# Layer 1 of edges: the third residual product before the own-row product, and the attribute products on two row halves of TensorE

### Which function is being tuned?

```python
def _L1_gnn_ref(x, feature1, feature2, edge_index, batch, ...):   # feature1: E x 54, feature2: E x 18
    src, dst = edge_index[0], edge_index[1]
    x = _swish(x @ lin_W.T + lin_b)
    f1 = feature1 @ f1_W1.T @ f1_W2.T
    f2 = feature2 @ f2_W1.T @ f2_W2.T
    agg1 = segment_sum(f1 * x[src], dst, n)
    h1 = _swish((agg1 @ conv1_rel_W.T + conv1_rel_b + x @ conv1_root_W.T) @ lin1_W.T + lin1_b)
    agg2 = segment_sum(f2 * x[src], dst, n)
    h2 = _swish((agg2 @ conv2_rel_W.T + conv2_rel_b + x @ conv2_root_W.T) @ lin2_W.T + lin2_b)
    h = concatenate([h1, h2], axis=1) @ cat_W.T + cat_b + x
    for i in range(3):
        h = _swish(h @ lins_W[i].T + lins_b[i]) + h
    ...                                                          # graph norm over all nodes, final product
```

### What does the change do?

The attributes of 18 columns move to partitions 64 to 81 of the same ring slot, so each block's attributes arrive by two DMAs instead of one, and the weights follow (`FW1` on partitions 0 to 53, `FW2` on 64 to 127, zero from 82 on; rows 64 to 127 of the ring slots are cleared once at setup). The two attribute products become eight of 128 columns, which alternate between partitions 0 to 53 and 64 to 127. In the turn of `edges1`, the third residual product and its activation stand before the own rows' product and its activation.

```diff
@@ -15,6 +15,7 @@
 BLK = G * P
 F54, F18 = 54, 18
 FA = F54 + F18
+F18_AT = 64
 MID = 64
 SKIP = 1 << 17
 PENALTY = 3.0e38
@@ -229,7 +230,7 @@
             ident=sb("ident", [P, P]), eps=sb("eps", [P, 2]), ones=sb("ones", [1, P]), half=sb("minus_half", [P, 32]),
             w0=sb("w0", [P, 2, H]), wsum=sb("w0_sum", [P, H]), wneg=sb("w0_neg", [P, H]), b0=sb("b0_row", [P, H]),
             lin=sb("lin", [P, H]), A1=sb("A1", [P, H]), R1=sb("R1", [P, H]), A2=sb("A2", [P, H]), R2=sb("R2", [P, H]),
-            FW1=sb("FW1", [FA, H]), FW2=sb("FW2", [FA, H]), cat=sb("cat", [P, 2, H]), lins=sb("lins", [P, 3, H]),
+            FW1=sb("FW1", [F54, H]), FW2=sb("FW2", [P, H]), cat=sb("cat", [P, 2, H]), lins=sb("lins", [P, 3, H]),
             fin=sb("fin", [P, H]), finb=sb("fin_b_row", [P, H]),
             cols=sb("cols", [P, 16]), w2=sb("w2", [P, H]), b2=sb("b2_row", [P, H]), w3=sb("w3", [P, H]),
             b3=sb("b3_row", [P, H]), g3=sb("gamma_row", [P, H]), be3=sb("beta_row", [P, H]),
@@ -290,14 +291,14 @@
         KC = W // 4
         cnt_t = sb("cnt_tiles", [KC, 4, P])
         rownum = sb("row_numbers", [P, RPP], I32)
-        f1w1, f2w1 = sb("f1w1", [MID, FA]), sb("f2w1", [MID, FA])
+        f1w1, f2w1 = sb("f1w1", [MID, F54]), sb("f2w1", [MID, P])
         f1w2, f2w2 = sb("f1w2", [MID, H]), sb("f2w2", [MID, H])
         rel1, root1, rel2, root2 = (sb(n, [P, H]) for n in ("rel1", "root1", "rel2", "root2"))
         lin1, lin2 = sb("lin1", [P, H]), sb("lin2", [P, H])
         d_st, d_sd, d_mv, d_rs = sb("d_st", [P, 3, 6]), sb("d_sd", [P, 1]), first["d_mv"], first["d_rs"]
         fin0, finb0 = sb("fin_raw", [P, H]), sb("fin_b_raw", [P, H])
         ps_w = ctx.enter_context(nc.psum_tensor("ps_w", [P, 4, H], F32))
-        ps_f = ctx.enter_context(nc.psum_tensor("ps_f", [FA, 2, H], F32))
+        ps_f = ctx.enter_context(nc.psum_tensor("ps_f", [P, 2, H], F32))
         ps_b = ctx.enter_context(nc.psum_tensor("ps_b", [P, 2], F32))
         ps_k = ctx.enter_context(nc.psum_tensor("ps_links", [1, 2, P], F32))
         ps_c = ctx.enter_context(nc.psum_tensor("ps_carry", [P, 1], F32))
@@ -382,9 +383,9 @@
         def _(act):
             for d, v in loads[:len(READ_FIRST)]:
                 act.dma_start(d, v).then_inc(first_loaded, DMA)
-            act.wait_ge(pads_cleared, 2)
-            act.dma_start(f1w1[:, 0:F54], a["L1_gnn_f1_W1"]).then_inc(pad_weights, DMA)
-            act.dma_start(f2w1[:, F54:FA], a["L1_gnn_f2_W1"]).then_inc(pad_weights, DMA)
+            act.wait_ge(pads_cleared, 1)
+            act.dma_start(f1w1[:, :], a["L1_gnn_f1_W1"]).then_inc(pad_weights, DMA)
+            act.dma_start(f2w1[:, F18_AT:F18_AT + F18], a["L1_gnn_f2_W1"]).then_inc(pad_weights, DMA)
             for d, v in loads[len(READ_FIRST):]:
                 act.dma_start(d, v).then_inc(weights_loaded, DMA)
             act.wait_ge(chain, 2)
@@ -397,7 +398,6 @@
 
         @block.gpsimd
         def _(pool):
-            nc.gpsimd.memset(f1w1[:, :], 0.0).then_inc(pads_cleared, 1)
             nc.gpsimd.memset(f2w1[:, :], 0.0).then_inc(pads_cleared, 1)
             nc.gpsimd.memset(s["ident"][:, :], 0.0).then_inc(consts, 1)
             nc.gpsimd.memset(s["eps"][:, 0:1], LN_EPS).then_inc(consts, 1)
@@ -444,6 +444,7 @@
         def _(dve):
             nc.vector.memset(ones[:, :], 1.0).then_inc(shift_clear, 1)
             nc.vector.memset(shifted[:, :], 1.0).then_inc(shift_clear, 1)
+            nc.vector.memset(ring["own"][F18_AT:P, 0:4], 0.0)
             dve.wait_ge(mask_loaded, 2 * DMA)
             nc.vector.tensor_tensor(cont[:, :], dst_r[:, :], prv_r[:, :], ALU.is_equal).then_inc(masks, 1)
             dve.wait_ge(masks, 1)
@@ -579,8 +580,10 @@
                     sp.dma_start(e_v[e], oe[:, e % 2]).then_inc(e_saved[e % 2], DMA)
                 if t == NB:
                     for b in range(4):
-                        sp.dma_start(ring["own"][0:FA, b].rearrange("p j f -> p (j f)"),
-                                     a["edge_attr_T"][:, b * BLK:(b + 1) * BLK]).then_inc(to_edges1["ea_in"][b], DMA)
+                        for at, lo, hi in ((0, 0, F54), (F18_AT, F54, FA)):
+                            sp.dma_start(ring["own"][at:at + hi - lo, b].rearrange("p j f -> p (j f)"),
+                                         a["edge_attr_T"][lo:hi, b * BLK:(b + 1) * BLK]).then_inc(
+                                             to_edges1["ea_in"][b], DMA)
                         sp.dma_start(ring["cont"][:, b, :],
                                      tab["cont"][:, b * BLK:(b + 1) * BLK].broadcast_to([P, BLK])).then_inc(
                                          to_edges1["cont_in"][b], DMA)
@@ -967,7 +970,7 @@
             return s["cols"][:, c:c + 1]
 
         rows, own = ring["rows"][:, 0:4], ring["rows"][:, 4:8]
-        ea = ring["own"][0:FA, 0:4].rearrange("p b j f -> p b (j f)")
+        ea = ring["own"]
         cont, ends = ring["cont"], sb("q_ends", [P, 4, BLK], BF16)
         xT, xs, oT, xx = sb("q_xT", [P, 2, BLK]), sb("q_xs", [P, 2, BLK]), sb("q_oT", [P, 2, BLK]), sb("q_xx", [P, 2, BLK])
         m1, m2 = sb("q_m1", [P, BLK]), sb("q_m2", [P, BLK])
@@ -1024,7 +1027,9 @@
                     sp.wait_ge(turned, turned_before(t - 4) + 2)
                     sp.dma_start(own[:, t % 4], own_v[t]).then_inc(own_in[t % 4], DMA)
                     after(sp, f_ready, t - 3)
-                    sp.dma_start(ea[:, t % 4, :], a["edge_attr_T"][:, t * BLK:(t + 1) * BLK]).then_inc(ea_in[t % 4], DMA)
+                    for at, lo, hi in ((0, 0, F54), (F18_AT, F54, FA)):
+                        sp.dma_start(ea[at:at + hi - lo, t % 4].rearrange("p j f -> p (j f)"),
+                                     a["edge_attr_T"][lo:hi, t * BLK:(t + 1) * BLK]).then_inc(ea_in[t % 4], DMA)
                     after(sp, scanned2, t - 3)
                     sp.dma_start(cont[:, t % 4, :],
                                  tab["cont"][:, t * BLK:(t + 1) * BLK].broadcast_to([P, BLK])).then_inc(cont_in[t % 4], DMA)
@@ -1117,11 +1122,13 @@
                     nc.tensor.matmul(flat(bank_u2), s["A2"][:, :], run2[:, n.of(2), :],
                                      start=False, stop=True).then_inc(u_done2, 1)
                 if t.live(EB):
-                    pe.wait_ge(ea_in[t.of(4)], landed(4, t))
+                    pe.wait_ge(ea_in[t.of(4)], landed(4, t, 2))
                     after(pe, mul2, t.b)
-                    nc.tensor.matmul(flat(bank_f1), s["FW1"][:, :], ea[:, t.of(4), :], start=True, stop=True)
-                    nc.tensor.matmul(flat(bank_f2), s["FW2"][:, :], ea[:, t.of(4), :],
-                                     start=True, stop=True).then_inc(f_ready, 1)
+                    for j in range(G):
+                        nc.tensor.matmul(bank_f1[:, j, :], s["FW1"][:, :], ea[0:F54, t.of(4), j, :], start=True, stop=True)
+                        i = nc.tensor.matmul(bank_f2[:, j, :], s["FW2"][F18_AT:P, :], ea[F18_AT:P, t.of(4), j, :],
+                                             start=True, stop=True)
+                    i.then_inc(f_ready, 1)
                 n = t.back(1)
                 if n.live(EB):
                     pe.wait_ge(h1_ready, n.b + 1)
@@ -1186,13 +1193,13 @@
                 if n.live(EB):
                     act.wait_ge(u_done2, n.b + 1)
                     nc.scalar.activation(h2[:, n.of(2), :], flat(bank_u2), ACT.Silu, bias=col(B2)).then_inc(h2_ready, 1)
+                n = t.back(2)
+                if n.live(EB):
+                    residual(2, n)
                 if t.live(EB):
                     act.wait_ge(lined_o, t.b + 1)
                     after(act, r0_ready, t.b - 1)
                     nc.scalar.activation(xx[:, t.of(2), :], flat(bank_l), ACT.Silu, bias=col(LIN_B)).then_inc(active_o, 1)
-                n = t.back(2)
-                if n.live(EB):
-                    residual(2, n)
                 if t.fixed and t.b == MASK_AT:
                     act.wait_ge(turned, before + 3)
                     nc.scalar.activation(mask16[:, 0:4, :], bank_t[0:MC, 0:4, :], ACT.Copy).then_inc(copied, 1)
```

More of the change, by code:

```diff
@@ L262, in build @@
                         for m in ("x_in", "xs_in", "xd_in", "pen_in")}
-            setup(nc, a, tab, s, first, arrivals, EB, NB)
+            setup(nc, a, tab, s, first, arrivals, ring, EB, NB)
             nodes01(nc, a, tab, s, first, arrivals, ring, to_edges1, NB, EB)
@@ L268, in build, with setup @@
         edges3(nc, tab, s, out, NB, EB)
-def setup(nc, a, tab, s, first, arrivals, EB, NB):
+def setup(nc, a, tab, s, first, arrivals, ring, EB, NB):
     with ExitStack() as ctx:
@@ L432, in _ @@
             nc.tensor.matmul(ps_w[:, 3, :], root2[:, :], lin2[:, :], start=True, stop=True)
-            nc.tensor.matmul(ps_f[:, 0, :], f1w1[:, :], f1w2[:, :], start=True, stop=True)
+            nc.tensor.matmul(ps_f[0:F54, 0, :], f1w1[:, :], f1w2[:, :], start=True, stop=True)
             nc.tensor.matmul(ps_f[:, 1, :], f2w1[:, :], f2w2[:, :], start=True, stop=True)
@@ L480, in _ @@
```

(12 more changed lines are left out.)

### What does the profiler show before the change?

How to read it: one execution, slowest core, us unless ns; L and a number is a source line. 1 busy time by engine, 2 the same in 40 slices (tenths; PEclk the granted TensorE clock), 3 DMA queues, 4 the chain that set the end, 5 groups by cost and what they waited for, 6 DMA issues and landing times. The chain is left out here.

```text
span 6539.7 us, 83389 instructions
## 1 busy us (share of the span) xinstructions
PE 5030.3 (77%) x20419; PEld 3029.4 (46%) x20419; DVE 4073.6 (62%) x7765; ACT 3384.3 (52%) x8245; POOL 4153.7 (64%) x4026
## 2 busy tenths in 40 slices
PE   6888888888888886999999989999968863232332
PEld 4544545555544443444444447677646642121221
DVE  4555554555555543777777779999956655454555
ACT  4656565666656553444444447777735442232333
POOL 5655555556555555666666628888866646767766
PEclk9999999999999998999999999999965565555555
DMA  3332333333333322455555559999955542222222
GB/s 101 110 95 97 98 97 102 100 101 104 96 102 95 103 92 79 155 151 156 157 154 155 154 185 380 380 393 385 376 153 156 158 122 78 73 72 72 74 74 62
DMA packets 471013, 955.82 MB, mean 146 GB/s; under 512 B 118094, under 2 KB 187770, under 8 KB 470808
## 3 DMA queue, kind: packets, MB, share of 16 engines
q1 hardware_dynamic: 365448, 802.80, 36.5%
q0 software_dynamic: 100352, 149.23, 8.8%
q10 hardware_dynamic: 5008, 1.60, 0.1%
HBM read 571.40 MB, written 387.38 MB: 147 GB/s over the span
## 5 line engine op out<-in xcount | busy, mean ns | idle before, releaser
L146 POOL DMA_INDIRECT ring_rows<-t_rows,home_cols x784 | 780.9, 996 | 570.9 <-PE q_ps L186 237.6
L829 DVE TENSOR_TENSOR p_r<-p_s,p_r 128x512 f32<-128x512 f32 x588 | 402.6, 687 | 568.7 <-ACT p_s L762 383.5
L649 POOL TENSOR_TENSOR p_rs<-p_guard,minus_half 128x12 f32<-128x12 f32 (+2 forms) x99 | 240.2, 2426 | 684.9 <-DVE p_guard L897 684.9
L762 ACT ACTIVATE p_s<-p_ps,cols 128x512 f32<-128x512 f32 x588 | 403.6, 686 | 446.7 <-remote 182.3
L153 POOL DMA_INDIRECT out<-u_res,scatter_cols x392 | 406.0, 1036 | 244.8 <-issue 129.6
L146 POOL DMA_INDIRECT u_rows<-t_rows,home_cols x392 | 396.9, 1013 | 165.1 <-issue 118.3
L639 POOL DMA_INDIRECT home<-edge_row_cols,scatter_cols x392 | 397.1, 1013 | 129.9 <-issue 119.2
L146 POOL DMA_INDIRECT p_xd<-in_x,dst_cols x392 | 403.5, 1029 | 108.6 <-issue 108.6
L146 POOL DMA_INDIRECT p_xs<-in_x,src_cols x392 | 393.6, 1004 | 123.5 <-issue 118.7
L1067 POOL DMA_INDIRECT home_cols<-home,src_cols x380 | 381.5, 1004 | 115.8 <-issue 115.8
L1886 PE MATMUL u_ps_o<-w,u_run 128*128 128x128 f32 x784 | 211.0, 420 | 234.3 <-issue 232.4
(11 more groups left out here) (289 smaller groups left out, 14185.4 us busy)
## 6 DMA issues: line engine op xcount, KB each, us to landing
p_x<-in_x SPq DMA_DIRECT2D x98, 512.0 KB
t_rows<-p_o SPq DMA_DIRECT2D x98, 512.0 KB
hT<-p_r SPq DMA_DIRECT2D x98, 512.0 KB
q_hn<-hT SPq DMA_DIRECT2D x98, 512.0 KB
r_h<-hT SPq DMA_DIRECT2D x98, 512.0 KB
r_x<-t_rows SPq DMA_DIRECT2D x98, 512.0 KB
t_rows<-r_y SPq DMA_DIRECT2D x98, 512.0 KB
t_rows<-r_x SPq DMA_DIRECT2D x98, 512.0 KB
```

Of the source, the lines that this page charges most:

```text
L146: nc.gpsimd.indirect_dma_start(out=rows[:, j, :], out_offset=None, in_=table, in_offset=bass.IndirectOffsetOnAxis(ap=idx[:, j:j + 1], axis ...
L649: nc.gpsimd.tensor_tensor(rs[:, q.of(2), lo:hi], guard[:, q.of(2), lo:hi], s["half"][:, lo:hi], ALU.pow).then_inc(rooted, 1)
L762: nc.scalar.activation(act_out[i][:, :], flat(bank_r), ACT.Silu, bias=col(LS0 + i)).then_inc(r_act[i], 1)
L829: nc.vector.tensor_tensor(hs[i + 1][:, n.of(4 if i == 2 else 2), :], act_out[i][:, :], hs[i][:, n.of(2), :], ALU.add).then_inc(r_added[i], 1)
```

### How fast was the old version?

| what | value |
|---|---|
| median of three runs | 6557.02 us (6554.19 to 6563.4) |
| profiled execution, time | 6541.45 us |
| profiled execution, span | 6539.7 us |
| mean granted TensorE clock | 0.844 |
| one turn of `edges1` (start of L1141, 3408.55 to 3421.26) | 12.71 us |
| stretch 3400 to 3600 us: busy TensorE, VectorE, GpSimd, ScalarE | 192.71, 156.53, 125.78, 89.75 us |
| same stretch: granted clock, DMA share | 1.00, 0.54 |

### What was predicted before the run?

TensorE was taken to bound the turns of layer 1's edges. Reordering and attribute products, 0.43 us each, give 0.86 us over 98 turns, 84 us: 6557 to 6473 us, range 6435 to 6560.

### Did it help?

The change made the kernel slower: 6617.55 us median of 10 runs (6593.51 to 6663.38) against 6550.05 us of the kernel before in the same series (10 runs, 6497.74 to 6567.95). The profiled execution was milder than the timed ones: 6563.12 us, a span of 6561.3 us at a mean granted clock of 0.845, against a span of 6539.7 us before.

What follows compares the result with a forecast made beforehand.

Steps and rivals of the forecast that it cites:

- TensorE sets the pace, so what it saves is saved: In the 98 turns of layer 1's edges, TensorE, busy 192.71 of 200 us, sets the pace of 12.71 us each.
- The order saves 0.43 us per turn: At the turn's end, a product behind the third residual product hides the wait for its bank: 0.43 us of TensorE idleness.
- The row halves run side by side and save 0.43 us per turn: Attribute products: 16 paired passes take nine slots, 1.09 us instead of 1.72; less 0.2 us for mode changes, 0.43 us saved.
- GpSimd, with 10.2 us of work per turn, still fits in 11.85 us: In the shortened turn of 11.85 us, GpSimd's work of about 10.2 us, pauses included, still fits.
- The rival: Attribute products: weight loads don't overlap, 0.42 us more per turn, and later q_xx returns 0.43: 6598 us; slower given 0.11.

### Why was the prediction wrong?

The forecast was 6473 us, 84 us less; the kernel became 67.5 us slower (6617.55 against 6550.05). The main cause is that TensorE's completion signals come late while GpSimd issues long uninterrupted rows of indirect DMAs. The changed turn runs into this far more often: 253 of 791 signals were over 0.3 us late between 2800 and 3750 us, 434 us in sum, against 16 of 816 and 12 us before. Without the 380 DMAs that fetch `home_cols` (the row numbers by which GpSimd then gathers) no signal was late, and the changed kernel took 6383.48 us where the kernel before, without them too, took 6485.09 (ratios to the kernel before with them 0.9768 and 0.9902).

- **TensorE sets the pace, so what it saves is saved.** Right for the kernel before, and wrong behind the change. In the changed kernel TensorE's last attribute pass began at 3401.60 us and VectorE, which multiplies its result, started only at 3404.82. The turn then ends with TensorE waiting for others, 1.20 us, because they learned late of what it had done.
- **The order saves 0.43 us per turn.** The mechanism held, and the size was too small: with the order alone a clean turn fell from 12.71 to 12.04 us, 0.67 us. The idle stretch was not all that the wait cost. The next product began 1.03 us after the start of the transposes (3410.44 against 3409.41), and with the order alone 0.44 us after it; and it took 1.10 us instead of 1.02. Together that is the 0.67. Not all of it arrived: 6501.2 us, ratio 0.9949, since 92 of 837 signals were late already.
- **The row halves run side by side and save 0.43 us per turn.** This was called the weakest term, and the size held: the pieces of the two halves start 0.01 us apart, the products hold TensorE for 1.09 us instead of 1.72, and clean turns fell from 12.04 to 11.61 us. The parts of the sum were off both ways, and that they cancel is luck. The eight pairs take eight slots of 0.11 us, 0.89 us, where the forecast had nine and 1.09; entering and leaving the halves took 0.40 us where it had 0.2: a gap of 0.09 us ahead (3400.62 to 3400.71), and about 0.10 us each in the first pair (0.21 us to the next), behind the last and in the first pass of the next product. Both sums give 1.29 us. That tiles load and multiply in parallel, which the Trainium skill states in TensorEngine Tiling (Array Packing), Key Properties, agrees with these rows.
- **GpSimd, with 10.2 us of work per turn, still fits in 11.85 us.** This is the step that failed. Its time did fit, but the step counted only whether GpSimd keeps up, and not what its DMAs do to another engine. The sixteen short passes fall into the second half of a row of eight DMAs (in one turn the row ran from 3394.08 to 3405.13 us, the passes from 3400.71 to 3401.87). Of the signals whose instruction ended less than 6 us into a row, 1 of 354 was late in the changed kernel; of those 9 to 12 us into it, 116 of 129. A shorter turn also leaves a shorter pause between rows (2.7 and 3.1 us in two turns before; 11.61 less 10.2 would leave 1.4 us), and sometimes none: with the new order alone one turn of 17.7 us ran beside sixteen DMAs without a pause.
- **The rival: the halves' weight loads don't overlap, and the later q_xx eats the gain of the order, 6598 us.** It came near the time by the wrong way. The loads overlap, and q_xx (the own rows' activation) delays nothing in a clean turn.

What tells the cause from the other readings: with the order alone the kernel was faster (ratio 0.9949), so ScalarE's new order is not the cost. With the pieces kept but each on all 128 rows it was slower (1.0058), with 58 of 70 attribute signals late, so two halves at work together are not needed for the delay. With whole products on the halves it was slower too (1.0093), so the pieces are not needed either. Signals of VectorE and ScalarE were never late where their events can be told apart (0 of 598 and 0 of 408 in the changed kernel, against 246 of 660 of TensorE), so it is not that all signals are slow. And with everything kept, but the `home_cols` DMAs held back until the pieces were done, it took 6497.49 us (0.9947).

Several things stay open. Which resource TensorE's signals and GpSimd's indirect DMAs share, no run shows. The load of the DMA engines alone is not it: their mean busy share was 0.95 while the signal of 3401.87 us was late in the changed kernel, and 1.06 from 3407 to 3409 us in the kernel before, where ScalarE followed a product's end by 0.04 us. The ends of products are modelled in the trace, so the product's last writes may be late too, and not its signal alone.

Which part of the change makes it so much worse is not shown. The order alone, with a clean turn of 12.04 us, had 92 late signals, pieces on all rows at 12.11 us had 201, whole products on the halves 190. What the last two share with the changed kernel, and the order alone lacks, is that the attributes of a block arrive by two DMAs instead of one; no run put that back alone. It doesn't suffice, since without the `home_cols` DMAs it was there and no signal was late.

And the profiled execution lost only 22 us of span against 67 us of the timed medians, so the profile shows a milder case than the timed runs, and the sizes read from it don't add up to their loss.

### What carries over to other kernels?

Before counting on a shorter turn, look at what the other engines do during it: an engine that has time to spare can still delay the bottleneck through its signals. Compare an instruction's end with the start of the one that waits for it, and not only with the releaser that is named; a gap that is there in most turns and absent in others (here the last full ones, 11.61 us) points to what runs beside it. If GpSimd issues long rows of indirect DMAs, hold some of them back by a wait, so that the dense TensorE stretch falls early in a row: here one added wait was worth 110 us. And try the parts of a change by themselves: here the new order alone (0.9949) gave as much as the whole change with that wait (0.9947).

### What did the runs show of the hardware?

- TensorE's completion signals can be late when GpSimd has been issuing indirect DMAs for over 6 us without a pause (4 of 2078 late below 6 us, over six kernels): by a median of 3.2 us for the attribute products of the changed kernel, by up to 9.0 us with whole products on the halves. In the changed kernel about two thirds of the late ones arrived 0.9 to 1.4 us after the end of the row's last DMA. Without the `home_cols` DMAs, so with four of these DMAs in a turn instead of eight, none of 868 was late.
- Signals of VectorE and ScalarE were on time beside the same DMAs (0 of 598 and 0 of 408 late in the changed kernel).
- Two products on row halves of 64 ran side by side in float32, in pieces of 128 columns (1.09 us for the two) and as whole products of 512 columns too, though the program has one behind the other: the clean turn was 11.58 us with whole products and 11.61 with alternating pieces. The cutting into pieces bought nothing. Entering and leaving the halves took about 0.40 us of TensorE's time per turn.
- A late signal can cost the clock: behind 6.34 us of idle TensorE the granted clock was 0.50 from 3345 to 3352 us and the product took 2.05 us instead of 1.02.
